# Attention and expert kernel: side work moved to other slots, three buffers for scaled query groups, value products of a part in one slot

### What does this kernel compute?

```python
# B, N, C = 32, 375, 192; KEEP = 262; H, D = 12, 16; E, F = 8, 768
scores = einsum('bnd,d->bn', layernorm(x) * gamma + beta, w) + b
h = take_along_axis(x, top_k(scores, 262).indices, axis=1)
qkv = (layernorm(h) @ w_qkv + b_qkv).reshape(B, 262, 3, 12, 16).transpose(2, 0, 3, 1, 4)
attn = einsum('bhnd,bhmd->bhnm', q * 16 ** -0.5, k)
attn = softmax(einsum('bhnm,hg->bgnm', attn, w_l) + b_l, axis=-1)
attn = einsum('bhnm,hg->bgnm', attn, w_w) + b_w
h = h + einsum('bhnm,bhmd->bnhd', attn, v).reshape(B, 262, C) @ w_proj + b_proj
# xf = layernorm(h): top 2 of 8 experts by xf @ router_w.T, weights from a softmax
out = h + sum_e w_e * ((silu(xf @ Wg[e].T) * (xf @ Wu[e].T)) @ Wd[e].T)
```

### Which lines change?

Values are multiplied in one slot for each half of the tiles and no longer in three. The mixing product runs four slots behind the scores and no longer three, with one buffer more for probabilities and for mixing matrices. Query groups go through three buffers. Most slot numbers are new, and splitting a query group has a slot on ScalarE and one on VectorE of its own. GpSimd's work of a sample is in another order, its last query group and the sending of slot numbers lie one sample later, and the normalised rows are made by VectorE. The start of the kernel is reordered: the first sample's selection comes before that of the next two, constants of the routing are made later, and the split bias rows are made before the first transposed rows are copied.

```diff
-P_RING = 5
-Z_RING = 4
+P_RING = 6
+Z_RING = 5
...
-LAG_T = 3
+LAG_T = 4
...
+Q_RING = 3
...
-        PROJ, N2T, ROUTE, POS = 8, 16, 18, 23
-        HN, HNT, QQ, KK, VV = 0, 1, 3, 5, 10
-
-        AV = (19, 4)
-        VALUES_OUT = (23, 7)
-
-        STATS, MEANS, DOTS, WIDE, TURN, RANK = 3, 4, 5, 10, 11, (14, 15, 18)
-
-        FIRST_HALVES = {1: 1, 2: 5, 3: 8}
+
+        PROJ, N2T, ROUTE, POS = 9, 18, 20, 24
+        HN, HNT, QQ, KK, VV = 19, 1, 3, 5, 11
+
+        AV = (20, 6)
+        VALUES_OUT = (23, 8)
+
+        STATS, MEANS, DOTS, WIDE, TURN, RANK = 1, 2, 3, 11, 13, (14, 15, 16, 17, 18, 18)
...
-        HALF_SLOTS = {(0, 0): 11, (0, 1): 12, (1, 0): 15, (1, 1): 16, (2, 0): 25, (2, 1): 26, (3, 0): RT, (3, 1): RT + 7}
...
+        HALF_SLOTS = {(0, 0): (7, 9), (0, 1): (9, 12), (1, 0): (20, 21), (1, 1): (20, 22),
+                      (2, 0): (RT + 3, RT + 5), (2, 1): (RT + 3, RT + 7), (3, 0): (RT + 5, RT + 9), (3, 1): (RT + 5, RT + 9)}
+
+        FIRST_HALVES = {1: (1, 2), 2: (5, 6), 3: (6, 7)}
...
         def value_steps(b, r, prev, this):
 
-            steps = [(bb, p, r - AV[p]) for bb, p, have in ((b, 0, this), (b - 1, 1, prev)) if have]
-            return [(bb, p, s) for bb, p, s in steps if 0 <= s < QUADS]
+            return [(bb, p, s) for bb, p, have in ((b, 0, this), (b - 1, 1, prev)) if have and r == AV[p] for s in range(QUADS)]
...
+            sp.wait_ge(x_loaded[0], 16)
...
-            for s in range(AHEAD):
-                sel_score(s)
-            scatter(0)
-
-
+            sel_score(0)
             ch.link(pool.memset(qs[:], 0.0))
             ch.link(pool.memset(zsum[:], 1.0))
             ch.link(pool.memset(rz[:], 1.0))
-            ch.link(pool.memset(hres[:], 0.0))
-            ch.link(pool.memset(n2[:], 0.0))
-            ch.link(pool.memset(lg[:], 0.0))
+            scatter(0)
+            pool.sem_inc(prep_ready, 1)
+            for s in range(1, AHEAD):
+                sel_score(s)
             scatter(1)
...
-            pool.sem_inc(prep_ready, 1)
-            scatter(2)
+
+            def route_consts():
...
             def q_scaled(b, g):
 
                 k = b * NG + g
-                wait(pool, qh_lo, 2 * (k - 1))
+                wait(pool, qh_lo, 2 * (k - Q_RING + 1))
                 n = tiles_of(g)
                 for j in range(2):
-                    pool.tensor_tensor(q_full[:, g % 2, j, 0:n * ROWS].rearrange("p (r h q) -> p r h q", r=n, h=H),
+                    pool.tensor_tensor(q_full[:, k % Q_RING, j, 0:n * ROWS].rearrange("p (r h q) -> p r h q", r=n, h=H),
                                        qs[:, j, GT * QT * g:GT * QT * g + QT * n].rearrange("p (r q) -> p r q", r=n).unsqueeze(2).to_broadcast([128, n, H, QT]),
                                        wl[:, j, :].unsqueeze(1).unsqueeze(3).to_broadcast([128, n, H, QT]),
                                        ALU.mult).then_inc(q_full_ready, 1)
...
-            def send_ids(b):
+            def send_ids(b, first, count):
                 wait_apart(pool, slots_ready, b + 1, pool_passed)
-                for t in range(3):
+                for i in range(first, first + count):
+                    t, k = i // 2, i % 2
                     n = SIZES[t]
-                    for k in range(2):
-                        pool.indirect_dma_start(out=who, out_offset=bass.IndirectOffsetOnAxis(ap=slot_u[0:n, k, t:t + 1], axis=0),
-                                                in_=who_out[0:n, k, t, :], in_offset=None).then_inc(ids_sent, 16)
+                    pool.indirect_dma_start(out=who, out_offset=bass.IndirectOffsetOnAxis(ap=slot_u[0:n, k, t:t + 1], axis=0),
+                                            in_=who_out[0:n, k, t, :], in_offset=None).then_inc(ids_sent, 16)
 
             norm_c = Chain(pool, pool_norm, 7)
 
             def body(b, odd, prev, this, nxt, nxt2):
+
+
+                sent = b >= 2
+                if prev and this:
+                    q_scaled(b, 3)
+                if sent:
+                    send_ids(b - 2, 0, 2)
                 if nxt:
                     pool.wait_ge(qs_ready, b + 2)
                     q_scaled(b + 1, 0)
-                    k_again(b + 1, 1 - odd)
                 if b + AHEAD < B:
                     sel_score(b + AHEAD)
                 if nxt:
+                    k_again(b + 1, 1 - odd)
                     q_scaled(b + 1, 1)
+                if sent:
+                    send_ids(b - 2, 2, 2)
+                if nxt:
+                    q_scaled(b + 1, 2)
                 if prev:
                     normalize(b - 1)
-                if nxt:
-                    q_scaled(b + 1, 2)
+                if b + AHEAD < B:
+                    scatter(b + AHEAD)
+                if sent:
+                    send_ids(b - 2, 4, 2)
                 if this:
                     residual(b)
-                if nxt:
-                    q_scaled(b + 1, 3)
-                if nxt2:
-                    hn_make(b + 2)
-                if b + AHEAD < B:
-                    scatter(b + AHEAD)
-                if prev:
-                    if b == 1:
-                        pool.wait_ge(ids_zeroed, 16 * (BLANKS + 2))
-                    send_ids(b - 1)
-
-            hn_make(0)
+                if b == 1:
+                    pool.wait_ge(ids_zeroed, 16 * (BLANKS + 2))
+
             pool.wait_ge(w_loaded, 32)
             pool.wait_ge(qs_ready, 1)
             q_scaled(0, 0)
             k_again(0, 0)
             q_scaled(0, 1)
-            hn_make(1)
+            scatter(2)
             for g in range(2, NG):
                 q_scaled(0, g)
+            route_consts()
             later_consts()
             batches_ahead(pool, body)
+            send_ids(B - 1, 0, 6)
...
-            hnT_out(0)
-            q_out(0)
-            k_out(0, 0)
             for row in BL_ROWS:
                 ins = nc.scalar.activation(qh[row:row + 1, 3, :].rearrange("p (r h q) -> p r h q", r=RT, h=H),
                                            blr[row:row + 1, :].unsqueeze(1).unsqueeze(3).to_broadcast([1, RT, H, QT]), ACT.Copy)
             ins.then_inc(bl_hi, 1)
+            hnT_out(0)
+            q_out(0)
+            k_out(0, 0)
...
+            def hn_make(b):
+
+                wait(dve, hnT_psum, b)
+                dve.wait_ge(x_in_loaded, 32 * b + 32)
+                for t in range(3):
+                    n = SIZES[t]
+                    for to, of in ((slice(0, C), slice(0, C)), (slice(C, DUP), slice(CA, C))):
+                        ins = dve.tensor_scalar(hn[0:n, t, to], x_in[0:n, t, of], x_in[0:n, t, C:C + 1], x_in[0:n, t, C + 1:C + 2],
+                                                ALU.subtract, ALU.mult)
+                ins.then_inc(hn_ready, 1)
...
+                    for i, at in enumerate(RANK):
+                        if b + AHEAD < B and r == at:
+                            (count_above, count_equal)[i % 2](b + AHEAD, i // 2, VALUES)
...
+                    if b + 2 < B and r == HN:
+                        hn_make(b + 2)
...
+            def first_rows(s):
+
                 row_stats(s)
                 row_means(s)
                 row_dots(s)
+
+            first_rows(0)
+            dve.memset(qh[CB:CA, 3, :].bitcast(F32), 0.0)
+            ch.mark(dve.memset(kT[CB:CA, :].bitcast(F32), 0.0))
+            ch.sync()
             dve.wait_ge(consts_ready, 1)
             choose(0)
+            dve.memset(prob[96:128, :, 0:KEEP], 1.0)
+            for parity in range(2):
+                at = (4 * parity + 3) * KEEP
+                for row in BL_ROWS:
+                    ins = dve.memset(kT[row:row + 1, at:at + KEEP].bitcast(F32), 1.0)
+            ins.then_inc(prep_ready, 1)
+            for s in range(1, AHEAD):
+                first_rows(s)
             dve.wait_ge(w_loaded, 32)
             dve.tensor_scalar(bqk[:, 0:2], bqk[:, 0:2], SCALE, None, ALU.mult).then_inc(bq_ready, 1)
+            choose(1)
             dve.wait_ge(w_hi_ready, 1)
             for j in range(2):
                 for dst, src in w_blocks(j):
                     ins = dve.tensor_tensor(dst(wq[:, 2 * j + 1]), src, dst(wq[:, 2 * j]).bitcast(F32), ALU.subtract)
             ins.then_inc(w_lo_ready, 1)
-            for s in range(1, AHEAD):
-                choose(s)
-            dve.wait_ge(prep_ready, 2)
-            hnT_lo(0)
-            k_lo(0, 0)
-            v_out(0, 0)
+            hn_make(0)
+            choose(2)
             dve.wait_ge(bl_hi, 1)
             low = BL_ROWS[1]
             dve.tensor_tensor(qh[low:low + 1, 3, :].rearrange("p (r h q) -> p r h q", r=RT, h=H),
                               blr[low:low + 1, :].unsqueeze(1).unsqueeze(3).to_broadcast([1, RT, H, QT]),
                               qh[low:low + 1, 3, :].bitcast(F32).rearrange("p (r h q) -> p r h q", r=RT, h=H), ALU.subtract).then_inc(bl_ready, 1)
+            hnT_lo(0)
+            hn_make(1)
+            k_lo(0, 0)
+            v_out(0, 0)
```

(80 more changed lines are left out.)

### Where does the old version spend its time?

The page is one execution under the profiler, slowest core; times in us unless marked ns, Lnnn a source line. Parts: engine busy times, 40 slices in busy tenths (PEclk is TensorE's granted clock), DMA queues, the critical chain, the costliest instruction groups (busy, mean ns, idle before and its releaser), DMA issues.

```text
span 2728.8 us, 70483 instructions
## 1 busy us (share of the span) xinstructions
PE 2510.2 (92%) x21633; PEld 2275.8 (83%) x21634; DVE 1566.6 (57%) x5115; ACT 1658.2 (61%) x4906; POOL 1697.2 (62%) x2063
## 2 busy tenths in 40 slices
PE   1799999999999999999999999919999999999998
PEld 1688888888888888888888889818888888888887
DVE  4576777777677777777777775552333333333332
ACT  1677777777787777877777777743333333333333
POOL 5667777777777777777777775434444444444444
PEclk9899999999999999999999999969999999999999
DMA  2111111111111111111111110082222222222222
GB/s 62 34 27 26 30 28 30 32 25 35 26 30 28 31 29 27 34 27 31 27 32 28 24 26 15 19 263 35 38 36 36 36 37 37 35 36 37 37 37 29
DMA packets 124203, 101.73 MB, mean 37 GB/s; under 512 B 48309, under 2 KB 113013, under 8 KB 123826
## 3 DMA queue, kind: packets, MB, share of 16 engines
q0 software_dynamic: 41856, 41.42, 9.2%
q1 hardware_dynamic: 82098, 57.12, 8.6%
HBM read 59.15 MB, written 39.05 MB: 36 GB/s over the span
## 4 chain that ended last, share of the span: by engine, by line
PE 66%; ACT 12%; DVE 9%; issue 6%; POOL 5%; DMA 2%; ACTq 0%; POOLq 0%; SPq 0%; DVEq 0%
PE bank L1146 18%; PE bank L1001 11%; PE bank L1012 10%; PE bank L1162 10%; PE bank L1026 5%; ACT prob L829 4%; PE bank L1036 3%; PE bank L1155 3%; PE bank L979 3%; ACT qh L824 2%; ACT wz L835 2%; DVE parts L1236 2%; POOL n L684 2%; ACT pT L843 2%; DVE qh L1273 2%
## 5 line engine op out<-in xcount | busy, mean ns | idle before, releaser
L1001 PE MATMUL bank<-kT,qh 128*120 128x262 f32 x4320 | 738.5, 301 | 8.0 <-DVE qh L1273 8.0
L1012 PE MATMUL bank<-wz,prob 121*88 121x120 f32 x5184 | 686.4, 268 | 38.4 <-ACT wz L835 33.4
L1012 PEld LDWEIGHTS bank<-wz,prob 121*88 121x88 f32 x5184 | 589.1, 158 | 72.6 <-ACT wz L835 71.4
L1001 PEld LDWEIGHTS bank<-kT,qh 128*120 128x120 f32 x4320 | 573.6, 185 | 42.8 <-issue 42.6
L843 ACT ACTIVATE pT<-bank 88x360 f32<-88x360 f32 (+1 forms) x864 | 400.6, 464 | 322.8 <-PE bank L1012 321.0
L1297 DVE TENSOR_REDUCE nmax<-bank 120x1 f32<-120x262 f32 x864 | 367.3, 425 | 329.0 <-PE bank L1001 320.6
L923 ACT ACTIVATE sg<-bank 128x256 f32<-128x256 f32 x414 | 158.6, 383 | 522.6 <-PE bank L1146 522.6
L1146 PE MATMUL bank<-wgu,x_hi 128*128 x1242 | 465.1, 429 | 1.4 <-DVE x_lo L1519 1.4
L647 POOL TENSOR_TENSOR q_full<-qs,late 128x840 f32<-128x840 f32 (+1 forms) x256 | 401.3, 1589 | 74.6 <-DVE qh L1273 45.6
L829 ACT ACTIVATE prob<-bank,nmax 120x262 f32<-120x262 f32 x864 | 406.4, 470 | 44.4 <-DVE nmax L1297 43.1
L756 POOL DMA_INDIRECT out<-yo,to_row x138 | 220.9, 1601 | 332.6 <-DVE yo L1532 295.3
(11 more groups left out here) (171 smaller groups left out, 3492.4 us busy)
## 6 DMA issues: line engine op xcount, KB each, us to landing
xr<-x SPq DMA_DIRECT2D x32, 281.2 KB
wgu<-WgT SPq DMA_DIRECT2D x8, 768.0 KB, 12.3
wgu<-WuT SPq DMA_DIRECT2D x8, 768.0 KB, 14.5
wd<-WdT SPq DMA_DIRECT2D x1, 4608.0 KB, 29.0
x_in<-xs SPq DMA_DIRECT2D x32, 133.4 KB
x_res<-xs SPq DMA_DIRECT2D x32, 132.0 KB
out<-hres SPq DMA_DIRECT2D x32, 132.0 KB
n_rows<-n SPq DMA_DIRECT2D x32, 132.0 KB
```

The source lines that it names most:

```text
L1001: ins = pe.matmul(score_bank(r)[0:ROWS, 0:KEEP], qh[:, q, ROWS * r:ROWS * r + ROWS], kT[:, (4 * odd + k) * KEEP:(4 * odd + k + 1) * KEEP], ...
L1012: ins = pe.matmul(turned_bank(b, r)[0:TILE, H * n * t:H * n * (t + 1)].rearrange("p (h q) -> p h q", h=H), prob[0:ROWS + 1, (b * RT + r) % ...
```

### How fast was the old version?

| | |
|---|---|
| time before, median of 3 (lowest to highest) | 2728.43 us (2723.98 to 2733.52) |
| the profiled execution: its own time, its span | 2730.56 us, 2728.8 us |
| mean granted TensorE clock | 0.98 |
| TensorE matmul busy over the span | 2510.2 us (92%) |
| ScalarE, VectorE, GpSimd busy over the span | 1658.2 (61%), 1566.6 (57%), 1697.2 us (62%) |
| from 400 to 1000 us: TensorE, ScalarE, VectorE, GpSimd busy | 570.84, 461.51, 441.14, 448.42 us |
| from 0 to 130 us: TensorE busy | 55.72 us |
| ScalarE, mean of one: exponential, scaled mixing matrix, copy to `pT` | 470, 391, 464 ns |
| GpSimd, scaling half of a query group, mean of one | 1589 ns |

### What was predicted before the run?

TensorE was taken to set the pace in the attention stage, busy 570.84 of 600 us. Waits (-45), joined value products (-13) and start (-12) sum to -70 us, giving 2658 us, 2615 to 2705 in 8 of 10 cases.

### Faster or slower?

New time over old: 1.0363, so slower.

The kernel after takes 2828.21 us (median of 4, 2825.76 to 2829.54), the kernel before 2728.99 us beside it: ratio 1.0363, 95% interval 1.0343 to 1.0383. The change makes the kernel slower by 99 us.

The account below looks back on a forecast made before the run.

Parts of the forecast that it names:

- The waits: TensorE's waits for the scaled matrix (30.8 us) and the routing's transposed rows (14.6 us) would go: about -45 us.
- The joined value products: On TensorE, joining three value-product steps would save about 0.1 us at two seams, 64 times: about -13 us.
- The start: First scores, at 75.02 us, would come earlier as the bias row's splitting (3.69 us) overlaps selection: estimated -12 us.
- The wait for transposed normalised rows stays: TensorE's wait for the transposed normalised rows would remain because its slots stay; no saving was counted.
- The way to end slower: VectorE's normalised rows or GpSimd's late slot numbers overrun: 2 us in 32 samples, 64 us, 2735 us; slower had 0.10.

### Why was the prediction wrong?

The prediction was 2658 us, 70 us faster; measured were 2828.21 us, 99 us slower, an outcome to which it gave a chance of 0.10. The main cause is that VectorE and GpSimd hold each other up in work that TensorE then waits for. With GpSimd's scaling of the queries replaced by fills of the same buffers, which read nothing from SBUF and leave the scaled queries out, the kernel with the change took 2663.98 us and the one without it 2715.65: the change is then 52 us faster. With the scaling it is 99 us slower. The difference of 151 us is what the replacement shows, of the 170 us by which the prediction missed; the fills are 12% shorter than an undisturbed scaling (2.86 against 3.24 us for a group), so a part of it belongs to that.

What it does: an operation of VectorE with two inputs from SBUF and a GpSimd operation that reads SBUF do not run side by side; one waits until the other is over. `place`, an operation of VectorE on 3 elements per partition, took 0.22 us alone and 3.19 us when it began just behind two scalings of 3.22 us together (read with the normalising moved earlier and two splits later). In the kernel with the change three splits, VectorE's subtractions that split the scaled queries, took 4.08 us and the two scalings beside them 5.50, where undisturbed they take about 3 and 3.24. VectorE's addition `hres`, with one input in PSUM, ran beside the same scalings and was not held: all its 96 instances took 0.33 to 0.35 us. With fills in place of the scaling the splits had a mean of 1.01 us from 400 to 1600 us, and 1.34 with it. The Trainium skill, "SBUF — State Buffer", section "Who interferes with whom", states the rule: a VectorE instruction with two SBUF inputs contends with a GpSimd instruction that reads SBUF, not with one that only writes it; the page's summary of rules for kernel authors adds that the second one to issue blocks until the first finishes. The runs agree but for the last point: `place` stayed blocked over two scalings and not one.

The step that failed put a term at nothing without giving a reason: the gains were summed with the durations of the kernel before, as if work could change its slot without changing its length or coming late. Measured, scaling half a query group went from 1589 to 2023 ns on GpSimd and a split from 1070 to 1332 ns on VectorE, and TensorE's waits for the normalised rows and the one-hot rows, which these engines deliver, went from 13.5 to 175.5 us together. Point by point:

- **The waits, -45 us.** Right: the mixing product's wait for the scaled matrix went from 33.4 us to none, with 2.5 us for the copy to `pT` in its place, and the routing product's from 17.4 to 2.3 us.
- **The joined value products, -13 us.** Right in kind and too small. A slot with all of the second half lasts 3.33 us (scores at 1040.57 to scores at 1043.90), 2.08 more than a plain one of 1.25, where three steps cost 3 x 0.83 = 2.5. Over the whole kernel the same 4608 value products were busy for 174.7 us before and 142.9 us after, 32 us less.
- **The start, -12 us.** Right: the first scores came at 63.78 and no longer at 75.02 us, 11.2 us earlier. The prediction had worked out only the 3.69 us of one split; the rest was given without working, so its size came out by luck in part.
- **The wait for transposed normalised rows stays.** It fell, from 21.8 to 9.3 us.
- **The way to end slower.** It named VectorE's normalised rows and GpSimd's late slot numbers running past their slots, 64 us in all. Late work was right in kind; the reason and the place were others. TensorE waited 83.3 us for the earlier sample's normalised rows, which GpSimd reached late, and 92.2 us for the one-hot rows (the marks of each row's two experts), which VectorE reached late: some 5.5 us a sample. The time given for this way, 2735 us, leaves the start's 12 us out; by the prediction's own terms it is 2728 - 70 + 64 = 2722 us, and not slower.

The granted clock added to it. Behind the two of these waits that were read, of 2.6 and 3.7 us, it was at 1.2 GHz for some 3 us (0.54 and 0.53), and from 400 to 1000 us it was 0.94 and no longer 0.99. The score and mixing products were busy for 775.3 and 709.7 us, against 738.5 and 686.4 us for the same counts: 60 us more. With the fills they were busy for 748.7 and 682.9 us, 7 us more than before.

Order has a share too. Between the routing product and the product that needs the one-hot rows lay 10.4 us in a sample of the kernel before; with the change, without the wait, it is 6.1 us, since the second follows four slots behind and no longer five and the joined value products come ahead of both. Moving two splits out of these slots alone gave 2758.38 us, 70 us less, and cut the wait for one-hot rows from 92.2 to 32.8 us; part of that was collision, since those splits took 1.53 and 1.92 us for 1.0 each. Normalising earlier on GpSimd took the wait for the normalised rows away within the samples and gave 2801.07 us only: GpSimd's scaling, moved behind it, met `place`, for which TensorE then waited 37.7 us, and the wait for one-hot rows rose to 117.1 us. Both moves together gave 2783.22 us, slower than moving the splits alone. With fills 55.2 us of waiting for one-hot rows were left, behind the two splits that still stood ahead of them. With the value products one slot later, between the routing product and that use, the kernel took 2791.45 us and the wait was 64.8 us. How the 55.2 us divide between the splits' place and the shorter distance is not shown: fills and later splits together were not tried.

Left open: which part of the change makes the scaling meet work that TensorE waits for. The engines met before too, in an operation of the row selection (a mean of 1334 ns, 409 with fills), but there the fills took only 10 us from the kernel. Two buffers kept the scaling of a group behind an earlier group's split (GpSimd waited 45.6 us for that before and 4.9 us after), which speaks for the third buffer, but neither it alone nor the new slots alone were tried.

### What carries over to other kernels?

Before moving work of VectorE or GpSimd to another slot, list which operations read two tensors from SBUF on the one and read SBUF on the other, and look at what will run beside them at the new place: a mean taken where they don't meet does not hold where they do, and even a tiny operation can last as long as its neighbour's. Such a meeting costs little where nothing waits for either side, as in the kernel before, and much where the busiest engine does. A group whose mean is far above its shortest instance, with the other engine's operation ending at the same time, is the sign to look for. To price such sharing, replace one side by writes of the same length that read nothing, in the kernel before as well as after.

### What was not expected of the hardware?

A blocked operation on VectorE outlasted two GpSimd operations, not one: with the normalising earlier and the splits later, `place` took 3144 to 3200 ns in all 22 instances from 400 to 1600 us; in the one read in full it stood beside a pair of scalings of about 1.6 us each, so it did not get in between the two.
